# GpSimd copies the slots' weights out of the loaded slots, and a load of slots waits for transposes in place of evictions

### What does this kernel compute?

```python
# 64 images x 38 tokens = 2432 rows of 256, after embedding and attention
def _expert(h, g, u, d):                       # g, u: 704 x 256, d: 256 x 704
    return jnp.einsum('...i,hi->...h', jax.nn.silu(h @ g.T) * (h @ u.T), d)

shared_out = _expert(x, sg, su, sd)
probs = jax.nn.softmax(x @ wr.T + rb, axis=-1)            # 7 routed experts
scores, idx = jax.lax.top_k(probs, 2)
scores = scores / scores.sum(axis=-1, keepdims=True)
w = jnp.sum(scores[..., None] * jax.nn.one_hot(idx, 7), axis=-2)
out = shared_out
for e in range(7):
    out = out + w[..., e:e + 1] * _expert(x, rg[e], ru[e], rd[e])
```

### Which lines change?

GpSimd copies the two weights of each partition into the new tile `slot_w`, just before it copies the row numbers; one increment of `ids_ready` covers both copies. The eviction reads its scale from `slot_w` and waits for `ids_ready` of its own tile. The load of tile k waits for the transposes of tile k-2 (`xT4_made`) in place of its evictions; its wait for `ids_ready` stays.

```diff
-    (ident, w_stage, xn_all, bounds, pow_consts, ids), top = region(w_end, [
+    (ident, w_stage, xn_all, bounds, pow_consts, ids, slot_w), top = region(w_end, [
         ("ident", [P, P], F32), ("w_stage", [P, 2, PIECE], F32), ("xn_all", [P, TILES, SLOT_COLS], F32),
-        ("bounds", [P, EXPERTS], I32), ("pow_consts", [P, 2], F32), ("ids", [P, 2, 2], I32)])
+        ("bounds", [P, EXPERTS], I32), ("pow_consts", [P, 2], F32), ("ids", [P, 2, 2], I32), ("slot_w", [P, 2, 2], F32)])
...
             if t.step >= 2:
-                sp.wait_ge(y_out, t.k - 1)
+                sp.wait_ge(xT4_made, t.k - 1)
                 sp.wait_ge(ids_ready, t.k - 1)
             sp.dma_start(xg[:, t.slot, 0:SLOT_HALVES],
...
             if t.step >= 2:
                 pool.wait_ge(added, 16 * SLOT_HALVES * (t.k - 1))
+            nc.gpsimd.tensor_copy(slot_w[:, t.slot, 0:SLOT_HALVES], xg[:, t.slot, 0:SLOT_HALVES, SLOT_WEIGHT])
             nc.gpsimd.tensor_copy(ids[:, t.slot, 0:SLOT_HALVES], xg[:, t.slot, 0:SLOT_HALVES, SLOT_ID]
                                   ).then_inc(ids_ready, 1)
...
         def routed_results(t):
             act.wait_ge(down_made, t.n + 1)
+            act.wait_ge(ids_ready, t.k + 1)
...
                 last = nc.scalar.activation(yo[:, t.slot, half], banks[:, 5 + half, 0:DIM], ACT.Identity,
-                                            scale=xg[:, t.slot, half, SLOT_WEIGHT:SLOT_WEIGHT + 1])
+                                            scale=slot_w[:, t.slot, half:half + 1])
```

### What did one profiled run look like?

How to read it: one execution, slowest core, us unless ns; L and a number is a source line. 1 busy time by engine, 2 the same in 40 slices (tenths; PEclk the granted TensorE clock), 3 DMA queues, 4 the chain that set the end, 5 groups by cost and what they waited for, 6 DMA issues and landing times.

```text
span 823.2 us, 19885 instructions
## 1 busy us (share of the span) xinstructions
PE 709.8 (86%) x7398; PEld 605.5 (74%) x7398; DVE 413.8 (50%) x892; ACT 352.2 (43%) x628; POOL 259.8 (32%) x356
## 2 busy tenths in 40 slices
PE   3588978898999999977669948999999999999992
PEld 2367766677888888966568936887888888888882
DVE  5477546366666665365686522434344434434431
ACT  3345334344455564556454322433433433433441
POOL 1333343234333433223237540322313312312322
PEclk9799879888899998997679978999999999999997
DMA  5334388324223221156657530313223213313312
GB/s 189 127 106 134 85 228 192 97 75 134 74 77 96 67 81 53 52 162 218 214 169 236 154 116 20 50 30 52 45 32 51 46 31 51 48 29 51 51 27 26
DMA packets 67221, 77.69 MB, mean 94 GB/s; under 512 B 25732, under 2 KB 58284, under 8 KB 67028
## 3 DMA queue, kind: packets, MB, share of 16 engines
q1 hardware_dynamic: 56340, 58.08, 23.9%
q0 software_dynamic: 10816, 18.71, 12.1%
HBM read 45.88 MB, written 30.89 MB: 93 GB/s over the span
## 4 chain that ended last, share of the span: by engine, by line
PE 51%; DMA 14%; DVE 11%; POOL 9%; ACT 7%; issue 6%; SPq 1%; DVEq 1%; ACTq 0%; POOLq 0%
PE banks L1306 15%; DMA xg<-xslot_d 7%; PE banks L1085 6%; PE banks L1151 5%; POOL xslot_d L538 5%; PE banks L1323 5%; PE banks L1133 5%; PE banks L1198 4%; PE banks L1167 3%; ACT yo L747 2%; PE banks L1241 2%; PE banks L1268 2%; DVE prod L1012 2%; ACT silu L726 2%; DMA w_stage<-in_pieces 2%
## 5 line engine op out<-in xcount | busy, mean ns | idle before, releaser
L1306 PE MATMUL banks<-xh,expert_w 128*128 128x256 f16 x1650 | 195.3, 275 | 3.9 <-issue 3.9
L1306 PEld LDWEIGHTS banks<-xh,expert_w 128*128 x1650 | 160.8, 99 | 28.5 <-issue 9.3
L560 POOL DMA_INDIRECT out<-yo,ids x50 | 77.6, 1551 | 178.6 <-ACT yo L747 170.9
L1323 PE MATMUL banks<-expert_w,hT 128*128 (+1 forms) x900 | 113.1, 272 | 1.8 <-DVE hT L1028 1.8
L1323 PEld LDWEIGHTS banks<-expert_w,hT 128*128 128x128 f16 (+1 forms) x900 | 85.3, 97 | 17.6 <-issue 7.6
L726 ACT ACTIVATE silu<-banks 128x512 f32<-128x512 f32 x75 | 44.8, 597 | 121.8 <-PE banks L1306 121.8
L1198 PE MATMUL banks<-xTs,expert_w 128*128 128x128 f16 x1254 | 87.6, 235 | 8.7 <-DVE yos L932 4.3
L1198 PEld LDWEIGHTS banks<-xTs,expert_w 128*128 128x128 f16 x1254 | 82.0, 107 | 12.6 <-issue 9.0
L1012 DVE SCALAR_TENSOR_TENSOR prod<-banks,silu 128x512 f32<-128x512 f32 x50 | 34.6, 692 | 98.6 <-ACT silu L726 98.6
L1028 DVE TENSOR_TENSOR hT<-prod,hT 128x512 f16<-128x512 f32 x75 | 51.9, 692 | 53.0 <-ACT hT L735 53.0
L1133 PE MATMUL banks<-xnT,mqk 128*128 128x152 f16 x768 | 65.9, 245 | 13.9 <-DVE prob L865 11.2
(11 more groups left out here) (145 smaller groups left out, 926.9 us busy)
## 6 DMA issues: line engine op xcount, KB each, us to landing
w_stage<-in_pieces SPq DMA_DIRECT2D x24, 768.0 KB, 4.8
pix<-in_patches SPq DMA_DIRECT2D x19, 384.0 KB, 3.8
xslot_d<-zero_row POOLq DMA_DIRECT2D x2, 3225.0 KB, 25.4
xg<-xslot_d SPq DMA_DIRECT2D x25, 258.0 KB, 2.7
h_d<-h SPq DMA_DIRECT2D x19, 128.0 KB, 3.1
v_d<-v SPq DMA_DIRECT2D x19, 128.0 KB, 2.6
vbd<-v_d SPq DMA_DIRECT2D x64, 38.0 KB
attn_d<-ob SPq DMA_DIRECT2D x32, 76.0 KB
```

The source lines that it names most:

```text
L560: pool.indirect_dma_start(out[:], bass.IndirectOffsetOnAxis(ap=ids[:, t.slot, half:half + 1], axis=0), yo[:, t.slot, half], None, compute_ ...
L1306: last = nc.tensor.matmul(banks[:, bank, ROUTED_TILE * block:ROUTED_TILE * block + ROUTED_TILE], pieces(d, wp, slice(cols + P * block, col ...
L1323: last = nc.tensor.matmul(banks[:, 5 + half, 0:DIM], hT[0:rows, t.slot, hp, block, P * half:P * half + P], pieces(2, wp, slice(DIM * block ...
```

### How long did it take before?

| | before |
|---|---|
| median of 3 runs (range) | 820.12 us (819.93 to 826.91) |
| profiled execution | 825.06 us, its span 823.2 us |
| busy: TensorE matmul | 709.8 us (86%) |
| busy: TensorE weight load | 605.5 us (74%) |
| busy: VectorE | 413.8 us (50%) |
| busy: ScalarE | 352.2 us (43%) |
| busy: GpSimd | 259.8 us (32%) |
| `xg<-xslot_d` loads | 25, 258.0 KB each, 2.7 us from issue to landing |
| granted TensorE clock, 560 to 800 us | 1.00 of full speed |

### Faster or slower?

Change in run time: -1.3%.

Median of the changed kernel 811.88 us (810.51 to 814.51, 4 runs), of the kernel before in the same comparison 822.63 us (819.93 to 826.91, 4 runs): ratio 0.9866, 95% interval 0.9832 to 0.99. The kernel is 1.3% faster. That is 10.8 us by the medians; 6 us were forecast. The forecast started from 820.12 us for the kernel before, which took 822.63 us in this comparison.

What follows compares the result with a forecast made beforehand. TensorE was taken to bound the routed stage, kept up by waits for slot loads: 820.1 us less 6.7 us, a little given back, so 6 us gained and 814.1 us forecast, range 812.3 to 817.0.

Steps and rivals of the forecast that it cites:

- That the transposes of a tile wait for the load of its slots, and that the load waits for the evictions: Routed stage: load issued right after evictions; TensorE waits 16.8 us, 6.7 us over 20 steps without tile 0's 10.1.
- That GpSimd's extra copy and ScalarE's new wait cost nothing: One more GpSimd copy of about 0.19 us a tile and ScalarE's wait for an earlier copy lie off the path.
- the feared case: Evictions and loads wait for GpSimd's row-number copy: nothing gained, 25 copies of 0.19 us on the path, 825 us.
- That the buffer comes free some 20 us ahead of the transposes, so that the wait goes altogether: Slots' load goes out after GpSimd's row-number copy, some 20 us ahead of its transposes, with 2.7 us to land.
- 6.7 less a little: Gain in the routed stage: 6.7 us of waits, a little given back where other waits were hidden; taken as 6 us.
- a step without a wait: Step between the transposes at 779.55 and 791.62 us, the second without a wait, read as about 12.1 us.
- put it down to chance: Some of TensorE's waits for slot loads were longer by chance, one of them 1.4 us or so.

### Why was the prediction wrong?

It forecast the right direction by the right mechanism and gave 814.1 us with a range of 812.3 to 817.0; the kernel took 811.88 us, and gained 10.8 us (ratio 0.9866, 0.9832 to 0.99), not 6 us. A gain of over 1%, which came, had a chance of 0.07. Against the 820.1 us that the forecast started from the kernel gained 8.2 us; in the comparison itself the kernel before took 822.63 us.

- **That the transposes of a tile wait for the load of its slots, and that the load waits for the evictions: right, and the main cause.** The load was held by the evictions of the tile before the last, which read the slots' weights in the same buffer, and landed too late for the transposes. With the weights copied and the load waiting for the transposes of the tile before the last, the 23 steps from tile 1 to tile 24 shrank from 282.85 to 270.96 us. With the wait for the evictions put back alone, copy and new tile kept, the kernel was as slow as before (ratio 1.0004, 0.9974 to 1.0033), and the 23 steps took 281.53 us: the load's wait for the evictions is what the change took away and what the gain came from.
- **That GpSimd's extra copy and ScalarE's new wait cost nothing: right.** The same run shows it within its interval, and in the changed kernel TensorE goes from the transposes of one tile to those of the next in 11.78 us with no wait for slots. Of the feared case, 825 us with evictions and loads behind GpSimd's copies, one half is true and costs nothing: the load does go out when GpSimd has copied the row numbers (copy at 655.15 us, load at 655.41 us), but 19.5 us ahead of the transposes that need it.
- **That the buffer comes free some 20 us ahead of the transposes, so that the wait goes altogether: right.** The lead was 19.5 us. It could have been far less: a load released by the down product of the tile before the last, which lands about 0.9 us before it is needed, gave the same 270.96 us and a ratio of 0.9865.
- **"6.7 less a little": the step that failed.** The forecast gain was the recorded waits, 6.7 us, less something for waits hidden behind them: 6 us. The term took the idle time recorded before the transposes' matmuls (16.8 us less 10.1 us for tile 0) as the whole cost of the waits, and then took some off. It should have had some put on: 11.9 us were there. Each step between two late loads costs its recorded idle time and a fixed 0.22 us more. Of that, 0.16 us is that transposes that wait for no load begin 0.16 us before the modelled end of the matmuls ahead (545.33 against 545.49 us in the changed kernel), while idle time is counted from that modelled end; and 0.06 us is that transposes held up by their load take 0.66 in place of 0.60 us. Over the 20 steps with recorded idle time 0.22 us are 4.4 us. In the other three the load came only a little late: they have no recorded idle time at all but were 11.91, 12.15 and 12.07 us long and not 11.78 us, 0.8 us together. 6.7 + 4.4 + 0.8 = 11.9 us is what was measured. The forecast took the last of the three, up to the transposes at 791.62 us, as a step without a wait, though the weight loads there had waited 0.34 us. With the load held until the second silu of the tile before, later than in the kernel before, a step with 2.36 us of recorded idle time took 14.36 us, which is 11.78 + 2.36 + 0.22.

The Trainium skill says of this end in "Perfetto Trace Analysis", section "Tensor Engine Instruction (MATMUL, LD_WEIGHTS)", that the profiler estimates it from the instruction's size and doesn't observe it. This case's trace agrees: starts lie 0.16 us before recorded ends. The Trainium skill says in "TensorE: Matmul & The Clock Gate", section "Architectural detail: the array is 16× 32×32, not 1× 128×128", that TensorE's queue can pull a weight load ahead of matmuls in flight. The rows agree here too: with the load in time, the transposes' first weight load is at 650.15 us, 0.11 us ahead of its matmul at 650.26 us and ahead of the recorded end of the matmuls before (648.95 + 1.47 = 650.42 us), in the run with the load released by the down product; with the load late, in the kernel before, both are recorded within 0.01 us (644.47 and 644.48 us). TensorE's program waits for the slots ahead of both, so a late load stops both.

The profile of the kernel before held what was needed. The weight loads' own waits for the slots were 23.7 us, less 10.4 us for tile 0 13.3 us over 23 steps, 1.4 us above the measured 11.9 us, where 6.7 us lay 5.2 us below it. What part of the 0.22 us is the weight load that can't go ahead, and what part the matmuls before, which have run out by then, no run here tells apart. Why the wait for tile 5's load was 1.45 us, where the others were 0.2 to 0.4 us, stays open too: the forecast put it down to chance, but with the wait for the evictions put back it came at the same tile, 1.56 us long.

### What carries over to other kernels?

In all three kernels with late loads the steps lost more than the idle time before the matmuls and less than that before the weight loads. Over 23 steps the kernel before had 6.7 us and 13.3 us of them and lost 11.9 us; with the wait for the evictions put back it was 5.2 and 12.0 us against 10.6 us lost, and with the still later load 56.4 and 62.8 us against 61.5 us, the fallen clock left out. So read both as bounds of what a wait costs, and measure a held step from start to start against one where even the weight load had no idle time. A buffer that two engines read is free when the later of them is done; copying the few bytes that the later one needs into a tile of their own lets the next load go, and here that was worth 0.52 us a step (11.9 us over 23). The load had to be there only ahead of the first weight load that waits for it: 0.9 us of it gave as much as some 17 us.

### What did the runs show of the hardware that was not expected?

Pauses of 2.2 to 2.9 us in each step of some 14.4 us, with TensorE busy between them, went with a fallen granted clock in 9 of 23 steps (0.68 or 0.69 over the first 5.4 us of each; 18 matmuls in 3.30 us of one, where they take 2.13 us at 1.00), at 1.7 us each, in the one execution with the load held until the second silu of the tile before. The length of the pause alone doesn't decide it: it was 2.22 to 2.94 us ahead of the 9 falls, and 2.20 to 2.82 us where the clock stayed at 1.00. In the kernel before, with pauses of 0.2 to 0.4 us and one of 1.45 us, the clock stood at 1.00 from 530 to 800 us. So a load that is late by more costs beyond its own lateness, and the cost does not come in every step. The loads also landed a little later there: 3.0 us by the median, from issue to landing, against 2.6 or 2.7 us in the other kernels; that they fly beside the adds may be why, which no run isolates.

The undisturbed steps repeat to the hundredth of a microsecond (270.96 us for 23 steps in three executions of two kernels), while the start of the routed stage differs by 5.7 us between two executions of the same kernel.
